# Moving the cross sums, pair sums and MLP results of a recommender tower by one bank of triples

## The chip, the cores and the metric

The kernel runs on 1 core of one Trainium2 chip. The metric is device microseconds of one execution. The engines are named as in the profile: PE is the matrix engine (PEld its weight loads), DVE the vector engine, ACT the scalar engine, POOL the engine that issues the indirect gathers here, SP the one that issues the other DMAs.

## The reference, cut to what matters

26 table rows of 32 values are gathered for each of 2048 tokens, two CIN layers are summed over the 32 values, and the 256 sums go with 16 dense values through a three layer MLP:

```python
e = jnp.stack([tbl_0[ids[:, 0]], ..., tbl_25[ids[:, 25]]], axis=1)   # (2048, 26, 32)
x1 = jnp.einsum('bik,bjk,hij->bhk', e, e, W1) + b1[None, :, None]
x2 = jnp.einsum('bik,bjk,hij->bhk', x1, e, W2) + b2[None, :, None]
z = jnp.sum(jnp.concatenate([x1, x2], axis=1), axis=-1)              # (2048, 256)
h = jnp.concatenate([z, dense_ctx], axis=1)
h = jnp.maximum(h @ W_top1 + b_top1, 0.0)                            # 272 to 512
h = jnp.maximum(h @ W_top2 + b_top2, 0.0)                            # 512 to 256
y = h @ W_top3
```

## The kernel before

The 2048 tokens are 16 tiles of 128. The two layers are rewritten so that for each token only sums of products of three field values ("triples") and of two ("pairs") over the 32 values are wanted; the weights are folded together once, in a start-up phase that ends about 100 us into the span.

**The pipeline of a tile.** POOL gathers 20 of the 26 fields by indirect DMA into `rows` (two buffers; all 26 in the first two tiles). The six small tables are looked up on PE: DVE writes one-hot matrices (`find_rows`, L554 and L561), PE multiplies them with the tables (`look_up`, L658, 40 matmuls for the eight-part tables, 10 for the ten-part one), DVE adds the parts (`add_parts`, L569). DVE transposes the rows (L587) and writes, in two halves, the products of pairs and a block-diagonal copy of the values (`diag` and `pairs`, L605 to L615). PE turns these into triples: a tile has eight banks of triples (`triple_banks`, L720 and L724, four steps of one `acc_first` and one `acc_second` matmul each), and ACT copies each bank from `acc_first` and `acc_second` to `trip1` and `trip2` (L903, L907). There are two accumulators of each, so bank n waits for the copy of bank n-2.

**What is summed from the triples.** `sum_triples` adds 26 products into `acc_z` (L739; the trace shows an f32 product as two matmuls, so 52), and needs all eight banks copied. From the copied `trip2` SP then moves two folded columns (L347, six DMAs) and the pair sums (L350 and L352, eight DMAs, into `gram` and the last column of `trip2`), one DMA after the other, each set of a tile behind the wait for its last copy. `sum_cross` (L748, 6 products) waits for the folded columns (`folded`); `sum_pairs` (L767, L769, L771, 3 products) waits for `gram_ready`, the last of the eight DMAs, and for ACT's copy of the cross sum. ACT copies both sums to `z` (L917, L924). Then come seven MLP results, `mlp_result(r)`: 0 to 3 are the first layer (L790 to L792), 4 and 5 the second (L799), 6 the third (L805). Each is copied by ACT (L931, L935, L940), and results alternate between two accumulators; result 0 waits for both sums, results 1 to 3 for the copy of the one before, results 4 and 5 for the copies of 0 to 3, result 6 for that of 5.

**The order on PE is written by hand**, in `tile` of the PE program. While PE makes the eight banks of a tile, it puts the sums and results of the tile before behind single banks, by the table `MLP_AFTER` and two tests on the bank number:

```python
        MLP_AFTER = {2: 0, 3: 1, 4: 2, 5: 3, 6: 4, BANKS_PER_TILE - 1: 5}
```

So the order was: bank 0, cross sum, bank 1, pair sum, bank 2, look-up of 40, result 0, bank 3, result 1, bank 4, result 2, bank 5, look-up of 10, result 3, bank 6, result 4, bank 7, result 5, sum of triples, result 6. `tile` of the ACT program copies in the same order. Tiles 1 to 13 on PE carry look-ups, the last two none; the first look-ups of all stand behind banks 0 and 1 of tile 1. DVE works one tile ahead of PE: its first half for the next tile waits for bank 3, its second half for bank 7.

Of the kernel before, what the change touches and what calls it, by code (L numbers as in the profile page):

```python
# [12 lines left out]
TOKENS, FIELDS, EMB, DENSE = 2048, 26, 32, 16  # L13
# [11 lines left out]
BANKS_PER_TILE = 2 * BANKS_PER_HALF  # L25
# [74 lines left out]
def build(nc, dense_ctx, ids, tables, w_top1, b_top1, w_top2, b_top2, w_top3, w1, b1, w2, b2, ids_small, rows8, rows10, out):  # L100
    ctx = ExitStack()
    with ctx:
# [3 lines left out]
        def sem(name):  # L106
            return ctx.enter_context(nc.semaphore(name))
# [108 lines left out]
        triples_copied = sem("triples_copied")  # L216
# [12 lines left out]
        z_copied = sem("z_copied")  # L229
# [17 lines left out]

        MLP_AFTER = {2: 0, 3: 1, 4: 2, 5: 3, 6: 4, BANKS_PER_TILE - 1: 5}  # L250
        assert NA == BANKS_PER_TILE + 1


# [19 lines left out]
        def through(i, q, each, more=0):  # L273


            return i * (TILES_PER_BLOCK * each) + (q * each + more)

        def columns(q):

            q %= TILES_PER_BLOCK  # L280
            return slice(P * q, P * (q + 1))
# [6 lines left out]
        def wait_for(eng, semaphore, value):  # L288


            if not isinstance(value, int) or value > 0:
                eng.wait_ge(semaphore, value)
# [347 lines left out]
        def _(pe):  # L640
# [8 lines left out]
            def look_up(i, q, more, group):  # L649

                onehot, num, per, first = ((onehot8, N8, PER8, 0), (onehot10, N10, PER10, SMALL_BLOCKS8))[group]
                pe.wait_ge(onehot_ready, through(i, q, ONEHOTS, more * ONEHOTS + (PER8 if group == 0 else ONEHOTS)))

                wait_for(pe, look_added, through(i, q, 2, 2 * more + group))
                for f in range(num):
                    at = SPLITS * EMB * f
                    for a in range(per):
                        ins = nc.tensor.matmul(  # L658
                            acc_look[:, at:at + SPLITS * EMB], onehot[:, a, f, :],
                            small_parts[:, first + per * f + a].rearrange("p s k -> p (s k)"),  # L660
                            start=(a == 0), stop=(a == per - 1))
                ins.then_inc(look_done, 1)
# [47 lines left out]
            def triple_banks(i, n):  # L710

                half, s = divmod(n, BANKS_PER_HALF)
                if s == 0:

                    pe.wait_ge(half_ready, i * (HALVES * HALF_STEPS) + HALF_STEPS * (half + 1))

                wait_for(pe, triples_copied, i * (2 * BANKS_PER_BLOCK) + 2 * (n - 1))
                for x in range(BANK_STEPS):
                    t = BANK_STEPS * s + x
                    nc.tensor.matmul(  # L720
                        acc_first[n % 2][0:FIRST, FIELDS1 * G * x:FIELDS1 * G * (x + 1)],
                        pairs[half % 2][:, t, 0:FIRST],
                        diag[half % 2][:, t, :, :].rearrange("p j g -> p (j g)"), start=True, stop=True)
                    ins = nc.tensor.matmul(  # L724
                        acc_second[n % 2][0:SECOND, SECOND_FIELDS * G * x:SECOND_FIELDS * G * (x + 1)],
                        pairs[half % 2][:, t, FIRST:COLS],
                        diag[half % 2][:, t, SECOND_FROM:FIELDS1, :].rearrange("p j g -> p (j g)"),
                        start=True, stop=True)
                ins.then_inc(triples_done, 1)

            def sum_triples(i, q):

                cols = columns(q)

                pe.wait_ge(triples_copied, through(i, q + 1, 2 * BANKS_PER_TILE))

                wait_for(pe, z_copied, through(i, q, 2))
                for j in range(FIELDS):
                    nc.tensor.matmul(acc_z[:, cols], weights1[0:FIRST, j, :], trip1[0:FIRST, j, cols],  # L739
                                     start=(j == 0), stop=False)  # L740

            def sum_cross(i, q):

                cols = columns(q)

                pe.wait_ge(folded, through(i, q + 1, 16 * FOLDED * SHARES))
                for c in range(UNFOLDED):
                    ins = nc.tensor.matmul(acc_z[:, cols], weights2[0:FULL, c, :], trip2[0:FULL, c, cols],  # L748
                                           start=False, stop=(c == UNFOLDED - 1))
                ins.then_inc(z_done, 1)  # L750
# [9 lines left out]
            def sum_pairs(i, q):  # L760

                cols = columns(q)

                pe.wait_ge(gram_ready, through(i, q + 1, 16 * NC))

                pe.wait_ge(z_copied, through(i, q, 2, 1))
                nc.tensor.matmul(acc_z[:, columns_first(q)], weights1[0:FIRST, ONE, :], trip1[0:FIRST, ONE, cols],  # L767
                                 start=True, stop=False)
                nc.tensor.matmul(acc_z[:, columns_first(q)], weights2[0:GRAM, SLOT_GRAM, :], gram[0:GRAM, cols],  # L769
                                 start=False, stop=False)  # L770
                nc.tensor.matmul(acc_z[:, columns_first(q)], weights2[0:ALL2, ONE1, :], trip2[0:ALL2, NC, cols],  # L771
                                 start=False, stop=True).then_inc(z_done, 1)
# [36 lines left out]
            def tile(i, q, look=True):  # L809
                for n in range(BANKS_PER_TILE):  # L810
                    triple_banks(i, BANKS_PER_TILE * q + n)
                    if isinstance(i, int) and i == 0 and n < 2:
                        look_up(0, 0, 0, n)
                    if look and n in (LOOK8_AFTER, LOOK10_AFTER):
                        look_up(i, q, 0, int(n == LOOK10_AFTER))
                    if n == 0:
                        sum_cross(i, q - 1)
                    if n == 1:
                        sum_pairs(i, q - 1)
                    if n in MLP_AFTER:  # L820
                        if isinstance(i, int) and MLP_AFTER[n] == 0:

                            pe.wait_ge(ring_emptied, JOBS)
                            pe.wait_ge(dense_w_loaded, 16 * STACK)
                        mlp_result(i, q - 1, MLP_AFTER[n])
                sum_triples(i, q)
                mlp_result(i, q - 1, RESULTS - 1)


            for n in range(BANKS_PER_TILE):  # L830
                triple_banks(0, n)
            weights_by_feature()
            sum_triples(0, 0)
            dense_by_feature()
            tile(0, 1)
            with pe.Fori(1, LAST_BLOCK) as i:
# [10 lines left out]
        def _(act):  # L847
# [78 lines left out]
            def copy_result(i, q, r):  # L926
                cols = columns(q)

                act.wait_ge(mlp_done, through(i, q, RESULTS, r + 1))
                if r < RES1:  # L930
                    ins = nc.scalar.activation(hid1[:, r, cols], acc_mlp[r % 2][:, cols], ACT.Relu,  # L931
                                               bias=bias_top1[:, r:r + 1])
                elif r < RES1 + RES2:
                    m = r - RES1
                    ins = nc.scalar.activation(hid2[:, m, cols], acc_mlp[r % 2][:, cols], ACT.Relu,  # L935
                                               bias=bias_top2[:, m:m + 1])
                else:

                    wait_for(act, y_stored, through(i, q, 16))
                    ins = nc.scalar.copy(y_now[:, cols], acc_mlp[r % 2][0:1, cols])  # L940
                ins.then_inc(mlp_copied, 1)

            def convert_ids(i, q, more):

                buf = (q + more) % 2
                act.wait_ge(ids_int_loaded[buf], i * 16 + 16 * ((q + more) // 2 + 1))

                wait_for(act, onehot_ready, through(i, q, ONEHOTS, ONEHOTS * (more - 1)))
                nc.scalar.copy(ids_half[buf], ids_int[buf]).then_inc(ids_half_ready, 1)

            def tile(i, q, look=True):
                for n in range(BANKS_PER_TILE):
                    if look and n == IDS_AFTER:
                        convert_ids(i, q, 1)
                    copy_triples(i, BANKS_PER_TILE * q + n)
                    if n == 0:
                        copy_second_sum(i, q - 1)
                    if n == 1:
                        copy_first_sum(i, q - 1)
                    if n in MLP_AFTER:  # L960
                        copy_result(i, q - 1, MLP_AFTER[n])
                copy_result(i, q - 1, RESULTS - 1)


# [58 lines left out]
```

## Time and profile before

| | |
|---|---|
| median of 3 runs | 542.03 us (541.34 to 544.45) |
| the profiled execution | 542.52 us, its span 540.8 us |
| PE busy | 482.0 us, 89% of the span |
| DVE, POOL, ACT busy | 68%, 67%, 33% |
| mean granted clock of PE | 0.962 of full speed |
| one tile on PE in the loop (356.77 to 385.10 us) | 28.33 us |

From slice 10 of 40 on, PE is shown as 9 tenths busy or more in every slice. A share of busy time does not say whether the last hundredths are gaps, so the timeline of one tile and the list of waits are the views to read. All times below are microseconds from the start of the span.

### The profile page before, as it was taken

How to read it: one execution, taken by the hardware profiler on the slowest of the kernel's cores; microseconds unless marked ns; L12 is line 12 of the kernel's file. 1: busy time of each engine (PE TensorE's matmuls, PEld its weight loads, DVE VectorE, ACT ScalarE, POOL GpSimd, SP SyncE). 2: the span in 40 equal slices, each digit the busy share in tenths (PEclk: the TensorE clock that was granted, in tenths of full speed). 3: DMA queues.
4: the chain of work that ended last, by engine and by line, in shares of the span. 5: the costliest groups of instructions: out<-in, count | busy, mean ns of one | idle time of the engine just before them, and what ended most of it. 6: DMA issues, size and time to landing. Idle time of an engine off the chain costs nothing.

```text
span 540.8 us, 12359 instructions
## 1 busy us (share of the span) xinstructions
PE 482.0 (89%) x4643; PEld 459.5 (85%) x4643; DVE 367.7 (68%) x1175; ACT 179.9 (33%) x515; POOL 363.3 (67%) x340
## 2 busy tenths in 40 slices
PE   3945555399999999999999999999999999999997
PEld 3525554399999999999999999999999999999996
DVE  5019999878686877869596858686868686748200
ACT  3742632133332424241424242424233332423332
POOL 6777877877777777777777777787778777500000
PEclk9986979599999999999999999999999999999999
DMA  7210015201212120202111121212121212000000
GB/s 211 67 15 12 11 23 129 49 15 20 47 19 47 18 50 12 53 11 42 21 30 33 21 42 20 44 19 44 20 45 18 45 17 49 11 10 5 9 5 3
DMA packets 25032, 18.39 MB, mean 34 GB/s; under 512 B 11024, under 2 KB 22604, under 8 KB 24879
## 3 DMA queue, kind: packets, MB, share of 16 engines
q0 software_dynamic: 10624, 5.46, 9.5%
q1 hardware_dynamic: 14382, 12.61, 7.5%
q8 instruction: 14, 0.23, 0.2%
q14 instruction: 12, 0.09, 0.1%
HBM read 15.48 MB, written 0.01 MB: 29 GB/s over the span
## 4 chain that ended last, share of the span: by engine, by line
PE 47%; SPq 24%; DVE 12%; DMA 6%; issue 5%; POOL 4%; ACT 1%; DVEq 0%
PE acc_first L720 16%; SPq L350 13%; PE acc_second L724 11%; SPq L347 11%; PE acc_look L658 6%; DMA trip<-trip 5%; POOL rows L378 4%; PE acc_mlp L790 3%; PE acc_mlp L799 3%; PE acc_mlp L791 3%; DVE late L466 2%; DVE diag L605 2%; DVE pairs L608 2%; PE acc_z L767 1%; PE acc_z L739 1%
## 5 line engine op out<-in xcount | busy, mean ns | idle before, releaser
L378 POOL DMA_INDIRECT rows<-in_tbl,ids_all x332 | 362.4, 1092 | 104.5 <-issue 102.5
L720 PE MATMUL acc_first<-diag,pairs 128*127 128x108 f32 x1024 | 205.2, 282 | 14.0 <-DVE pairs L615 14.0
L724 PE MATMUL acc_second<-diag,pairs 128*99 128x96 f32 x1024 | 171.8, 250 | 0.0
L720 PEld LDWEIGHTS acc_first<-diag,pairs 128*127 128x127 f32 x1024 | 155.7, 192 | 18.8 <-DVE pairs L615 14.9
L724 PEld LDWEIGHTS acc_second<-diag,pairs 128*99 128x99 f32 x1024 | 134.0, 168 | 0.0
L903 ACT COPY trip<-acc_first 127x432 f32<-127x432 f32 x128 | 66.5, 519 | 157.5 <-PE acc_second L724 157.3
L605 DVE COPY diag<-raw 32x416 f32<-32x416 f32 x128 | 71.5, 559 | 55.0 <-PE acc_second L724 51.7
L739 PE MATMUL acc_z<-trip,weights 127*128 127x128 f32 x832 | 97.1, 277 | 1.0 <-ACT weights L869 1.0
L739 PEld LDWEIGHTS acc_z<-trip,weights 127*128 127x128 f32 x832 | 94.1, 192 | 2.1 <-ACT weights L869 1.2
L608 DVE TENSOR_TENSOR pairs<-raw 128x288 f32<-128x288 f32 (+8 forms) x288 | 71.2, 317 | 0.0
L658 PE MATMUL acc_look<-sums 125*128 125x96 bf16 x700 | 35.9, 210 | 15.3 <-DVE sums L554 15.3
L615 DVE TENSOR_TENSOR pairs<-raw 128x1296 f32<-128x1296 f32 x32 | 47.9, 1497 | 0.0
L658 PEld LDWEIGHTS acc_look<-sums 125*128 125x128 bf16 x700 | 33.9, 100 | 15.6 <-DVE sums L554 15.6
L569 DVE TENSOR_REDUCE rows<-acc_look 128x160 f32<-128x480 f32 (+1 forms) x28 | 12.7, 452 | 47.8 <-PE acc_look L658 47.5
L587 DVE STREAM_TRANSPOSE raw<-rows 128x832 f32<-128x832 f32 x16 | 28.0, 1753 | 23.8 <-DMA rows<-in_tbl,ids_all 23.6
L612 DVE TENSOR_TENSOR pairs<-raw 128x128 f32<-128x128 f32 (+7 forms) x256 | 40.5, 229 | 0.0
L907 ACT COPY trip<-acc_second 99x144 f32<-99x144 f32 x128 | 36.4, 284 | 0.0
L554 DVE TENSOR_SCALAR sums<-sums,row_of 125x640 bf16<-125x640 f16 x112 | 36.0, 390 | 0.1
L799 PE MATMUL acc_mlp<-late,top 128*128 128x128 f32 x256 | 34.6, 279 | 0.5 <-ACT late L931 0.5
L940 ACT COPY y_now<-acc_mlp 1x128 f32<-1x128 f32 x16 | 4.1, 255 | 92.7 <-PE acc_mlp L805 92.7
L931 ACT ACTIVATE late<-acc_mlp,bias_top 128x128 f32<-128x128 f32 x64 | 24.1, 376 | 26.6 <-PE acc_mlp L792 26.6
L799 PEld LDWEIGHTS acc_mlp<-late,top 128*128 128x128 f32 x256 | 31.1, 192 | 0.7 <-ACT late L931 0.7
(97 smaller groups left out, 414.0 us busy)
## 6 DMA issues: line engine op xcount, KB each, us to landing
sums<-in_ids_small SPq DMA_DIRECT2D x15, 375.0 KB
rows<-in_tbl,ids_all POOLq DMA_INDIRECT x332
gram<-trip SPq DMA_DIRECT2D x112, 9.0 KB
pairs<-in_L_rec_W SPq DMA_DIRECT2D x1, 1664.0 KB, 6.8
trip<-trip SPq DMA_DIRECT2D x90, 13.5 KB
top<-in_W_top SPq DMA_DIRECT2D x2, 512.0 KB
sums<-in_rows SPq DMA_DIRECT2D x1, 625.0 KB
w_rows<-in_L_rec_W SPq DMA_DIRECT2D x1, 338.0 KB, 7.5
```

Of the source, the lines that this page charges most:

```text
L347: sp.dma_start(trip2[SECOND:FULL, SHARES * n + x, cols], trip2[FOLD * x:FOLD * (x + 1), UNFOLDED + n, cols]).then_inc(folded, 16)
L350: sp.dma_start(gram[MIXED * c:MIXED * (c + 1), cols], trip2[CROSS:SECOND, c, cols]).then_inc(gram_ready, 16)
L378: nc.gpsimd.indirect_dma_start(out=rows[t % 2][:, EMB * f:EMB * (f + 1)], out_offset=None, in_=tables[f], in_offset=bass.IndirectOffsetOnA ...
L605: nc.vector.tensor_copy(diag[half % 2][lanes, :, 0:FIELDS, g], x[lanes]).then_inc(half_ready, 1)
L608: nc.vector.tensor_tensor(dst[:, :, OFF_AB[d]:OFF_AB[d] + 2 * (NA - d)].rearrange("p t (s l) -> p t s l", s=2), ab[:, :, :, 0:NA - d], ab[ ...
L615: nc.vector.tensor_tensor(dst[:, :, FIRST:FIRST + CROSS].rearrange("p t (a b) -> p t a b", b=NB_), x[:, :, A0:B0].unsqueeze(3).broadcast_t ...
L658: ins = nc.tensor.matmul(acc_look[:, at:at + SPLITS * EMB], onehot[:, a, f, :], small_parts[:, first + per * f + a].rearrange("p s k -> p ...
L720: nc.tensor.matmul(acc_first[n % 2][0:FIRST, FIELDS1 * G * x:FIELDS1 * G * (x + 1)], pairs[half % 2][:, t, 0:FIRST], diag[half % 2][:, t, ...
L724: ins = nc.tensor.matmul(acc_second[n % 2][0:SECOND, SECOND_FIELDS * G * x:SECOND_FIELDS * G * (x + 1)], pairs[half % 2][:, t, FIRST:COLS] ...
L739: nc.tensor.matmul(acc_z[:, cols], weights1[0:FIRST, j, :], trip1[0:FIRST, j, cols], start=(j == 0), stop=False)
L799: ins = nc.tensor.matmul(acc[:, cols], top2[:, k, P * m:P * (m + 1)], hid1[:, k, cols], start=(k == 0), stop=(k == RES1 - 1))
L903: nc.scalar.copy(trip1[0:FIRST, :, tokens].rearrange("p j (t g) -> p t j g", g=G), acc_first[n % 2][0:FIRST, 0:BANK_STEPS * FIELDS1 * G].r ...
```

## The change

The cross sum, the pair sum and results 0 to 4 each stand one bank later: the cross sum behind bank 1, the pair sum behind bank 2 (and behind the look-up of 40 that already stood there), results 0 to 3 behind banks 3 to 6, result 4 behind bank 7. Result 5 is put in the middle of the sum of triples, which is cut into two halves of 13 products. ACT's copies are moved in the same way. The last tile's sums after the loop are as they were. No operation is added or taken away.

```diff
-        MLP_AFTER = {2: 0, 3: 1, 4: 2, 5: 3, 6: 4, BANKS_PER_TILE - 1: 5}
+        CROSS_AFTER, PAIRS_AFTER = 1, 2
+        MLP_AFTER = {3: 0, 4: 1, 5: 2, 6: 3, BANKS_PER_TILE - 1: 4}
+        LATE_RESULT = 5
+        TRIPLES_FIRST = FIELDS // 2
...
-            def sum_triples(i, q):
+            def sum_triples(i, q, lo, hi):
...
-                pe.wait_ge(triples_copied, through(i, q + 1, 2 * BANKS_PER_TILE))
-
-                wait_for(pe, z_copied, through(i, q, 2))
-                for j in range(FIELDS):
+                if lo == 0:
+
+                    pe.wait_ge(triples_copied, through(i, q + 1, 2 * BANKS_PER_TILE))
+
+                    wait_for(pe, z_copied, through(i, q, 2))
+                for j in range(lo, hi):
...
-                    if n == 0:
+                    if n == CROSS_AFTER:
                         sum_cross(i, q - 1)
-                    if n == 1:
+                    if n == PAIRS_AFTER:
                         sum_pairs(i, q - 1)
...
-                sum_triples(i, q)
+                sum_triples(i, q, 0, TRIPLES_FIRST)
+                mlp_result(i, q - 1, LATE_RESULT)
+                sum_triples(i, q, TRIPLES_FIRST, FIELDS)
                 mlp_result(i, q - 1, RESULTS - 1)
...
-                    if n == 0:
+                    if n == CROSS_AFTER:
                         copy_second_sum(i, q - 1)
-                    if n == 1:
+                    if n == PAIRS_AFTER:
                         copy_first_sum(i, q - 1)
                     if n in MLP_AFTER:
                         copy_result(i, q - 1, MLP_AFTER[n])
+                copy_result(i, q - 1, LATE_RESULT)
                 copy_result(i, q - 1, RESULTS - 1)
```

On PE, in the second tile of the loop's body, from bank 0 to result 0. Before (the rest of each bank and of each sum is left out; the words in brackets are the semaphores that the row waits for):

```order
L720 MATMUL acc_first0<-diag0,pairs0 127x108 [waits triples_copied]
...
L748 MATMUL acc_z<-trip2,weights2 128x128 [waits folded]
...
L720 MATMUL acc_first1<-diag0,pairs0 127x108 [waits triples_copied]
...
L767 MATMUL acc_z<-trip1,weights1 128x128 [waits z_copied,gram_ready]
L769 MATMUL acc_z<-gram,weights2 128x128
L771 MATMUL acc_z<-trip2,weights2 128x128
L292 REGISTER_ALU
L720 MATMUL acc_first0<-diag0,pairs0 127x108 [waits triples_copied]
...
L658 MATMUL acc_look<-sums 128x96 [waits look_added]
...
L790 MATMUL acc_mlp0<-late,top1 128x128 [waits mlp_copied,z_copied]
```

The same place in the changed kernel, where line numbers are 3 to 5 higher:

```order
L723 MATMUL acc_first0<-diag0,pairs0 127x108 [waits triples_copied]
...
L723 MATMUL acc_first1<-diag0,pairs0 127x108 [waits triples_copied]
...
L753 MATMUL acc_z<-trip2,weights2 128x128 [waits folded]
...
L723 MATMUL acc_first0<-diag0,pairs0 127x108 [waits triples_copied]
...
L661 MATMUL acc_look<-sums 128x96 [waits look_added]
...
L772 MATMUL acc_z<-trip1,weights1 128x128 [waits z_copied,gram_ready]
L774 MATMUL acc_z<-gram,weights2 128x128
L776 MATMUL acc_z<-trip2,weights2 128x128
L295 REGISTER_ALU
L723 MATMUL acc_first1<-diag0,pairs0 127x108 [waits triples_copied]
...
L795 MATMUL acc_mlp0<-late,top1 128x128 [waits mlp_copied,z_copied]
```

The wait for `gram_ready` now has bank 2 and the look-up of 40 in front of it too, and result 0 has only one bank between it and the pair sum.

On PE, the end of the same tile, behind bank 7. Before:

```order
L799 MATMUL acc_mlp1<-late,top2 128x128 [waits mlp_copied]
L799 MATMUL acc_mlp1<-late,top2 128x128 x3
L735 REGISTER_ALU
L739 MATMUL acc_z<-trip1,weights1 128x128 [waits z_copied,triples_copied]
L739 MATMUL acc_z<-trip1,weights1 128x128 x25
L803 REGISTER_ALU
L805 MATMUL acc_mlp0<-late,top3 1x128 [waits mlp_copied]
```

The same place in the changed kernel:

```order
L804 MATMUL acc_mlp0<-late,top2 128x128 [waits mlp_copied]
L804 MATMUL acc_mlp0<-late,top2 128x128 x3
L740 REGISTER_ALU
L744 MATMUL acc_z<-trip1,weights1 128x128 [waits z_copied,triples_copied]
L744 MATMUL acc_z<-trip1,weights1 128x128 x12
L804 MATMUL acc_mlp1<-late,top2 128x128 [waits mlp_copied]
L804 MATMUL acc_mlp1<-late,top2 128x128 x3
L744 MATMUL acc_z<-trip1,weights1 128x128 x13
L808 REGISTER_ALU
L810 MATMUL acc_mlp0<-late,top3 1x128 [waits mlp_copied]
```

Between bank 7 and the sum of triples stands result 4 in place of result 5, an operation of the same shape, and result 5 stands between the halves.

## Rows read from the trace of the kernel before

**Rows 1.** The page: busy us (share, instructions) of each engine, granted PE clock by slice.

```profile
PE 482.0 (89%) x4643; PEld 459.5 (85%) x4643; DVE 367.7 (68%) x1175; ACT 179.9 (33%) x515; POOL 363.3 (67%) x340
PEclk9986979599999999999999999999999999999999
```

**Rows 2.** Who waited for whom on PE: us in total, times, longest.

```profile
PE acc_look L658 <- DVE sums L554: 15.3, 2, 14.7
PE acc_z L767 <- DMA trip<-trip: 6.1, 14, 0.8
```

**Rows 3.** PE timeline, banks 0 to 2: start, length, line; in brackets idle before.

```profile
336.58 0.33 PE L724 MATMUL acc_second<-diag,pairs 128*99 128x96 f32 x2
336.75 1.53 PE L748 MATMUL acc_z<-trip,weights 126*128 126x128 f32 x12
338.12 0.37 PE L720 MATMUL acc_first<-diag,pairs 128*127 128x108 f32 x2
...
339.53 0.33 PE L724 MATMUL acc_second<-diag,pairs 128*99 128x96 f32 x2
340.11 0.49 PE L767 MATMUL acc_z<-trip,weights 127*128 127x128 f32 x2 [0.25 <-DMA trip<-trip]
340.44 0.39 PE L769 MATMUL acc_z<-gram,weights 126*128 126x128 f32 x2
...
340.88 0.37 PE L720 MATMUL acc_first<-diag,pairs 128*127 128x108 f32 x2
...
342.46 1.86 PE L658 MATMUL acc_look<-sums 125*128 125x96 bf16 x40
344.17 0.45 PE L790 MATMUL acc_mlp<-late,top 128*128 128x128 f32 x2
```

**Rows 4.** PE timeline: the pair sum with the longest and the shortest wait.

```profile
311.89 0.48 PE L767 MATMUL acc_z<-trip,weights 127*128 127x128 f32 x2 [0.80 <-DMA trip<-trip]
...
508.00 0.49 PE L767 MATMUL acc_z<-trip,weights 127*128 127x128 f32 x2 [0.19 <-DMA trip<-trip]
```

**Rows 5.** Chain that ended last, 327 to 341 us: start, length, what.

```profile
328.52 0.74 SPq L347
...
338.19 1.87 DMA trip<-trip
```

**Rows 6.** PE timeline, from the end of bank 7 to the next tile.

```profile
355.82 1.08 PE L799 MATMUL acc_mlp<-late,top 128*128 128x128 f32 x8
356.77 6.07 PE L739 MATMUL acc_z<-trip,weights 127*128 127x128 f32 x52
362.78 0.60 PE L805 MATMUL acc_mlp<-late,top 128*1 128x128 f32 x4
363.30 0.47 PE L720 MATMUL acc_first<-diag,pairs 128*127 128x108 f32 x2
```

**Rows 7.** ACT timeline: copy of the pair sum, last copy of bank 7.

```profile
341.08 0.27 ACT L924 COPY late<-acc_z 128x128 f32<-128x128 f32 x1 [0.48 <-PE acc_z L771]
...
356.44 0.28 ACT L907 COPY trip<-acc_second 99x144 f32<-99x144 f32 x1
```

**Rows 8.** PE timeline in tile 1, where the first look-ups are.

```profile
107.12 2.62 PE L748 MATMUL acc_z<-trip,weights 126*128 126x128 f32 x12
...
111.16 0.59 PE L658 MATMUL acc_look<-sums 125*128 125x96 bf16 x10
...
114.67 1.87 PE L658 MATMUL acc_look<-sums 125*128 125x96 bf16 x40 [0.60 <-DVE sums L554]
```

**Rows 9.** The page's group of gathers (count, busy, mean ns, idle before); the last gather.

```profile
L378 POOL DMA_INDIRECT rows<-in_tbl,ids_all x332 | 362.4, 1092 | 104.5 <-issue 102.5
...
467.19 1.30 POOL L378 DMA_INDIRECT rows<-in_tbl,ids_all  x1 [0.30 <-issue]
```

**Rows 10.** DVE timeline: transpose of the last tile, its first products.

```profile
477.22 1.78 DVE L587 STREAM_TRANSPOSE raw<-rows 128x832 f32<-128x832 f32 x1
486.75 2.28 DVE L605 COPY diag<-raw 32x416 f32<-32x416 f32 x4 [7.75 <-PE acc_second L724]
```

More of the change, by code:

```diff
@@ L832, in _ @@
             weights_by_feature()
-            sum_triples(0, 0)
+            sum_triples(0, 0, 0, FIELDS)
             dense_by_feature()
```

## The prediction

> **What bounds the kernel now.** I read the page first. PE is busy for 482.0 us of the span, every other engine for 68% or less, and from slice 10 on the granted clock stands at 9 tenths or more [rows 1]; so in the loop PE sets the pace at its full clock, and only PE's gaps can be won. The second view is the list of waits. Two things stop PE behind the start-up phase: the first look-ups, which wait for DVE (15.3 us in two waits), and the pair sum on line 767, which waits for a DMA in 14 tiles, 6.1 us in total, 0.8 at most [rows 2]. The third view is the timeline of one tile. Bank 0 and the cross sum run on without a break; then the pair sum stands still until the DMA lands [rows 3]. This happens in each tile from 2 to 15, for 0.19 to 0.80 us [rows 4]. The fourth view, the chain of waits, says why: after the last copy of bank 7 SP issues fourteen DMAs one by one, 0.74 us apart, from 328.52 us on, and the last lands 1.87 us after its issue, at 340.06 [rows 5]. The pair sum starts at 340.11. PE gets there too early, by its own order of work; nothing else in the tile waits as long.
>
> **What the change removes.** The idle time that the list of waits shows is smaller than what the wait costs, because matmuls overlap and their ends are modelled. From one pair of matmuls of line 724 to whatever follows the start-to-start distance is 0.17 us (336.58 to 336.75) [rows 3]. Before the pair sum it is 340.11 - 339.53 = 0.58, so 0.41 us are lost where the row says 0.25 idle. The difference of 0.16 is the overlap and is the same each time: 6.1 + 14 x 0.16 = 8.4 us. Behind the wait PE also starts without a weight load in hand. From the first product of the pair sum to the second it takes 340.44 - 340.11 = 0.33 us, while a product in the cross sum takes (338.12 - 336.75) / 6 = 0.23 [rows 3]. That is 0.10 more, 14 x 0.10 = 1.4 us.
>
> Is the wait gone, or only shorter? Its DMA lands 11.6 us after the last copy of bank 7 (328.5 to 340.06). In the changed order PE passes, from the same copy to the pair sum: the sum of triples (6.0), result 5 (0.95), result 6 (0.5) [rows 6], three banks of 1.6, the cross sum (1.4) and the look-up (1.7) [rows 3], together 15.4 us. It arrives 3.8 us behind the landing; in the two tiles without a look-up it has 13.7 us, 2.1 to spare. The landings move by under a microsecond from tile to tile [rows 4]. So I take the whole wait as gone. The cross sum's DMAs are issued before the pair sum's, and PE now comes to them a bank and result 5 later; it did not wait there before [rows 3].
>
> **What is moved in tile 1.** There the first look-up of 40 is followed by the cross sum, bank 1, the look-up of 10, and then PE waits 0.60 us, by the same correction 0.76, for DVE's next one-hot matrices [rows 8]. DVE can only write those once it has taken up the look-up of 10. Now the cross sum stands behind that look-up. The cross sum ran at half clock there (2.62 us against 1.53 in rows 3; the eighth digit of the granted clock is a 5 in rows 1), and bank 1 takes its place in the slow stretch, so the look-up of 10 comes some 1.2 us earlier and DVE's matrices with it: 113.4 instead of 114.6. PE gets to them, with the cross sum and bank 2 behind the look-up, at about the same time. The pair sum (0.7 us) is then still to be done, so about 0.5 us is won; the bounds are 0 and 0.76.
>
> **What is moved in the other tiles, and what covers it.** The sum of triples needs the copy of bank 7. Before, result 5 covered that copy (355.82 to 356.77), and it was just enough, since the copy ends at 356.72 [rows 6, 7]. Now result 4 stands there, eight matmuls of the same shape, so the cover is equal and the same small stop stays; without a cover it would cost 0.9 us a tile. Result 4 waits for the copy of result 3, as before one bank ahead of it. Result 5 between the two halves of the sum waits for copies that are a bank old, and result 6 has half a sum of triples (3 us) in front of it for the copy of result 5. Leaving `acc_z` open and coming back to it is a step that this trace does not show. Its neighbours are the step from a bank to the cross sum and back, with no loss, and that from the look-up to result 0, whose first product takes longer by some 0.06 us. I take zero, the row of the f32 sums, and keep 2 x 0.06 x 15 = 1.8 us as the other end. Below zero there is nothing, since no wait is taken away at that place. DVE waits for banks 3 and 7, which now end one result earlier in the tile; it can only gain. SP's wait for the last copy and its y stores come in the old order behind PE's. The end after the loop is the old code.
>
> **The sum.** 8.4 + 1.4 + 0.5 = 10.3 us off the profiled execution's own time of 542.52 us: 532.2. That execution stands 0.5 us above the median of the three runs, 542.03. The runs differ, I suppose, mostly by how long these waits were, and without them they should meet at the same end, so I take little off for it: **532.0 us**. In a loop tile the pitch should fall from 28.3 to about 27.7.
>
> **Rivals.** One: **the gathers become the pace.** A gather takes (362.4 + 104.5) / 332 = 1.41 us, 20 of them 28.1 us, which is more than the new pitch of PE. Gathers run ahead now, and nothing on POOL waits for DVE [rows 9]. The last is done at 468.5 and, with a landing as in rows 5, in place at some 470.4. Before, DVE transposed the last tile at 477.22 and then had to wait 7.75 us for PE until 486.75 [rows 10]. With 10.3 us less, and bank 3 ending one first-layer result earlier (five matmuls at 0.11, half a microsecond), that start is at about 475.9, and the transpose, begun at 470.4, ends at 472.2. So DVE will wait for rows in the late tiles, and 3.7 us remain until it is late for PE's bank 3. It decides from there. If the gathers stretched by the 2.3% by which DVE's work is packed closer, 362.4 x 0.023 = 8.3 us, then 4.6 us would come through, less what DVE is ahead of PE: 532 to 537. Against it: a gather's length shows no tie to PE's order, and the rows of the loop have slack. The Trainium skill (SBUF — State Buffer, section Who interferes with whom) says that POOL and the vector engine share a port pair which one of them holds for a whole instruction, so that gathers issued by POOL can starve behind vector copies; by that rule this rival has a mechanism, though what each vector instruction blocks would stay the same per tile, and no row here shows which gather was held by what.
>
> Two: **result 0 waits instead, and the kernel is slower.** Before, PE had 3.3 us between the pair sum and result 0 (340.88 to 344.17); now it has one bank, 1.6. ACT must copy the pair sum in that time, behind its copy of bank 2. The copy ended at 341.35, 0.47 us behind the pair sum [rows 3, 7]. So 1.1 us of cover are left, and the wait begins where ACT is later than that; it outweighs the gain at another 0.7 us a tile. ACT at 2.2 us behind the pair sum would give 15 x (2.2 - 1.6) = 9 us of it back, at 2.8 us 18: 550. Against it: ACT is busy a third of the time, and its copies of bank 2 start while the look-up of 1.7 us runs.
>
> Three: **the wait stays.** The pair sum also waits for ACT's copy of the cross sum. If that, and not the DMA, came last, the move would do nothing: 542. The chain names the DMA, and the cross sum's end lies a whole bank before it [rows 3, 5].
>
> **How the numbers follow.** The forecast has a chance of 0.83, the gathers 0.09, the wait that stays 0.04, result 0 0.04, of which a quarter would end within 0.5% of the time before. The range goes from 530.2 (the whole 0.76 in tile 1, the median's 0.5, and a microsecond for the spread of runs, whose lowest is 0.7 below their median) to 536.0 (1.8 for the return to the open sum, 2.4 for a run as high as 544.45 is above the median); it takes in most of the first rival. A difference of 0.5%, 2.7 us, is about what a measurement of this kernel can tell from none. Faster by more than that: 0.92; within it: 0.05; slower: 0.03.
>
> **What would show it.** In the changed profile the pair sum has no idle time before it, and its first product takes no longer than the next; the loop tile has a pitch of 27.6 to 27.8 us; the last of SP's DMAs lands some 2 to 4 us before the pair sum. PE's busy share goes up by about two hundredths with the same instruction count. DVE shows new waits of 1 to 5 us for gathered rows in the later tiles, and no bank waits for DVE. The sum of triples starts on ACT's copy as before. It is wrong if result 0 or a bank shows idle time on ACT, if a bank waits for products of pairs, if the second half of the sum starts late behind result 5, or if the PE clock falls in the loop.

## The result, and the profile after

The changed kernel takes 533.0 us (median of 6 runs, 531.62 to 533.5) against 541.95 us before on the same chip: a ratio of 0.9825 (95% interval 0.9805 to 0.9845), 9 us less. The forecast was 532.0. The profiled execution is one of 533.36 us, its span 531.6 us. The ratios here and below leave out slow runs, of which there is one in all, 541.18 us in the variant with results 4 and 5 together.

The chain that ended last, first of the kernel before, then of the changed one (shares of the span by engine, SPq being SP's DMA issues):

```profile
PE 47%; SPq 24%; DVE 12%; DMA 6%; issue 5%; POOL 4%; ACT 1%; DVEq 0%
```

```profile
PE 79%; DVE 13%; POOL 5%; issue 2%; DMA 1%; ACT 0%; DVEq 0%
```

Before, a quarter of the chain was SP issuing DMAs: at every pair sum it left PE. Now it stays on PE through the loop. The timeline of one tile on PE shows the same (line numbers are 3 to 5 higher than before; L772 is the pair sum, L795 a first-layer result, L804 results 4 and 5, L744 the sum of triples, L810 result 6):

```profile
329.51 0.60 PE L810 MATMUL acc_mlp<-late,top 128*1 128x128 f32 x4
...
336.27 1.87 PE L661 MATMUL acc_look<-sums 125*128 125x96 bf16 x40
337.98 0.45 PE L772 MATMUL acc_z<-trip,weights 127*128 127x128 f32 x2
338.27 0.39 PE L774 MATMUL acc_z<-gram,weights 126*128 126x128 f32 x2
...
340.29 0.41 PE L795 MATMUL acc_mlp<-late,top 128*128 128x128 f32 x2
...
349.41 1.08 PE L804 MATMUL acc_mlp<-late,top 128*128 128x128 f32 x8
350.36 3.17 PE L744 MATMUL acc_z<-trip,weights 127*128 127x128 f32 x26
353.37 1.06 PE L804 MATMUL acc_mlp<-late,top 128*128 128x128 f32 x8
354.26 3.07 PE L744 MATMUL acc_z<-trip,weights 127*128 127x128 f32 x26
357.26 0.60 PE L810 MATMUL acc_mlp<-late,top 128*1 128x128 f32 x4
```

No row has a bracket with idle time, where [rows 3, 4] had one in every tile. From result 6 to result 6 it is 357.26 - 329.51 = 27.75 us, and every tile with look-ups has that pitch to 0.01 us; before they ran from 28.2 to 28.8. SP's last DMA for that pair sum was issued at 332.27:

```profile
332.27 0.70 SPq L355 DMA_DIRECT2D trip<-trip  x1
```

With the landing of [rows 5], 1.87 us, it is in place at 334.1, 3.8 us before the pair sum starts. (Landings differ: by the waits of [rows 4] one takes up to 0.6 us longer than another.)

**Where the 9 us are.** From tile 1's result 6 to tile 15's it was 134.99 to 528.46 us before and is 135.29 to 519.32 now: 393.47 against 384.03, 9.4 us less. Tile 1 from its first look-up to its result 6 is 0.35 us shorter (31.05 to 30.70), the start-up before it 0.65 us longer, the end 0.1 shorter. Together 9.2 us, as the difference of the two profiled executions (542.52 - 533.36).

### The profile page after: what moved, and what is told of

The parts are those of the page before. It is cut to its first block, busy times and chain, and to the rows that moved or that the text cites. A ratio compares the mean times of both kernels' runs of the same rounds, so it can differ in the third digit from the quotient of the medians.

```text
span 531.6 us, 12359 instructions
## 1 busy us (share of the span) xinstructions
PE 478.1 (90%) x4643; PEld 457.9 (86%) x4643; DVE 370.3 (70%) x1175; ACT 178.1 (33%) x515; POOL 348.5 (66%) x340
## 4 chain that ended last, share of the span: by engine, by line
PE 79%; DVE 13%; POOL 5%; issue 2%; DMA 1%; ACT 0%; DVEq 0%
PE acc_first L723 21%; PE acc_z L744 17%; PE acc_second L727 15%; PE acc_look L661 6%; PE acc_mlp L804 6%; POOL rows L381 5%; PE acc_z L753 4%; PE acc_mlp L795 3%; PE acc_mlp L796 3%; DVE late L469 2%; DVE diag L608 2%; PE acc_mlp L810 2%; DVE pairs L611 2%; DVE pairs L618 1%; DVE sums L557 1%
## 5 line engine op out<-in xcount | busy, mean ns | idle before, releaser
L381 POOL DMA_INDIRECT rows<-in_tbl,ids_all x332 | 347.7, 1047 | 104.7 <-issue 102.6
L608 DVE COPY diag<-raw 32x416 f32<-32x416 f32 x128 | 72.8, 569 | 52.8 <-PE acc_second L727 49.5
L744 PE MATMUL acc_z<-trip,weights 127*128 127x128 f32 x832 | 99.6, 277 | 1.0 <-ACT weights L876 1.0
L744 PEld LDWEIGHTS acc_z<-trip,weights 127*128 127x128 f32 x832 | 95.3, 192 | 2.1 <-ACT weights L876 1.2
L590 DVE STREAM_TRANSPOSE raw<-rows 128x832 f32<-128x832 f32 x16 | 28.2, 1765 | 25.1 <-DMA rows<-in_tbl,ids_all 24.9
L804 PE MATMUL acc_mlp<-late,top 128*128 128x128 f32 x256 | 34.2, 277 | 0.5 <-ACT late L938 0.5
L804 PEld LDWEIGHTS acc_mlp<-late,top 128*128 128x128 f32 x256 | 31.1, 192 | 0.7 <-ACT late L938 0.7
L942 ACT ACTIVATE late<-acc_mlp,bias_top 128x128 f32<-128x128 f32 x32 | 11.7, 367 | 58.6 <-PE acc_mlp L804 58.6
L795 PE MATMUL acc_mlp<-late,top 128*128 128x128 f32 x128 | 27.2, 294 | 0.4 <-ACT late L931 0.4
```

The costliest lines, as they stand in the source:

```text
L381: nc.gpsimd.indirect_dma_start(out=rows[t % 2][:, EMB * f:EMB * (f + 1)], out_offset=None, in_=tables[f], in_offset=bass.IndirectOffsetOnA ...
L608: nc.vector.tensor_copy(diag[half % 2][lanes, :, 0:FIELDS, g], x[lanes]).then_inc(half_ready, 1)
L795: nc.tensor.matmul(acc[:, cols], top1[:, 0, chunk], z[:, 0, cols], start=True, stop=False)
L804: ins = nc.tensor.matmul(acc[:, cols], top2[:, k, P * m:P * (m + 1)], hid1[:, k, cols], start=(k == 0), stop=(k == RES1 - 1))
```

## The experiments

Eight kernels were run. The theory is that the pair sum's wait for SP's row of DMAs is the whole gain, and that the other moves serve only to keep new waits away.

**The changed kernel again**, with its three variants on one chip.

> The changed kernel once more, beside the three variants that follow, as the time they are held against. Every theory expects 532 to 533.5 us.

Measured: 532.44 us, ratio to before 0.9810 (0.9783 to 0.9836). The loop's pitch is 27.75 us again.

**The cross sum back behind bank 0.**

```diff
-        CROSS_AFTER, PAIRS_AFTER = 1, 2
+        CROSS_AFTER, PAIRS_AFTER = 0, 2
```

> The changed kernel with the cross sum back behind bank 0; the pair sum and the results stay where the change put them. Theory: the whole gain comes from the pair sum's wait for its DMA, and the cross sum's move pays nothing in the loop, since its DMAs land long before; it costs only the 0.3 us that tile 1 won. 533.2 us, within 0.3 of the changed kernel. Rival: the cross sum's later place is part of the gain, by giving its own folded columns time; then a wait shows before the cross sum and the time is 535 or more.

Measured: 534.19 us, ratio 0.9832 (0.9808 to 0.9856), 1.7 above the changed kernel on that chip, where 0.3 were expected. The loop does not say so: result 6 of tiles 1 and 15 stand at 136.45 and 520.48 us, 384.03 apart, to the hundredth as in the changed kernel, and no wait stands before the cross sum. The difference lies ahead of it. This is DVE in the start-up, at the transpose of the second tile:

```profile
79.56 1.75 DVE L590 STREAM_TRANSPOSE raw<-rows 128x832 f32<-128x832 f32 x1 [1.28 <-DMA rows<-in_tbl,ids_all]
```

It waits 1.28 us for gathered rows, whose last gather was issued at 77.08 us; in the repeat of the changed kernel that was 74.47 and the transpose started at 78.20 without a wait. Against the repeat, tile 1's result 6 comes 1.7 us later (136.45 against 134.76): 1.4 us of that stand before the first look-up (105.74 against 104.36), and 0.3 us in tile 1, as expected. So the cross sum's later place is worth nothing in the loop, and this execution was late by its gathers. The profile is of one of the five runs; that the others were late by the same cause is not shown.

**Results 4 and 5 both behind bank 7, the sum of triples whole again.**

```diff
-                sum_triples(i, q, 0, TRIPLES_FIRST)
                 mlp_result(i, q - 1, LATE_RESULT)
-                sum_triples(i, q, TRIPLES_FIRST, FIELDS)
+                sum_triples(i, q, 0, FIELDS)
                 mlp_result(i, q - 1, RESULTS - 1)
```

> The changed kernel with results 4 and 5 both behind bank 7, and the sum of triples whole again. Theory: the sum of triples starts late by the copy of bank 7 in each of 15 tiles, 0.03 us of distance and 0.10 us for a first product without a loaded weight; with a second result as cover both go, 15 x 0.13 = 2.0 us: 531.0 us. Rival: result 5 in the middle is needed, as the change has it, or pays by itself: 533 or more.

Measured: 530.36 us, ratio 0.9765 (0.9742 to 0.9789). The theory's size: the pitch is 27.61 us instead of 27.75, in the profile 15 x 0.14 = 2.1 us. PE's timeline at the place:

```profile
346.16 1.98 PE L804 MATMUL acc_mlp<-late,top 128*128 128x128 f32 x16
347.97 5.97 PE L744 MATMUL acc_z<-trip,weights 127*128 127x128 f32 x52
353.87 0.60 PE L810 MATMUL acc_mlp<-late,top 128*1 128x128 f32 x4
```

The sum of triples takes 5.90 us (347.97 to 353.87), where before it took 6.01 [rows 6]: its first product has its weight ready, since two results cover the copy of bank 7 and not one. That is 0.11 of the 0.14 us; the rest is the two results side by side, 1.81 us against 0.95 + 0.89 apart.

**Result 6 between the halves of the sum.**

```diff
-                sum_triples(i, q, 0, TRIPLES_FIRST)
                 mlp_result(i, q - 1, LATE_RESULT)
-                sum_triples(i, q, TRIPLES_FIRST, FIELDS)
+                sum_triples(i, q, 0, TRIPLES_FIRST)
                 mlp_result(i, q - 1, RESULTS - 1)
+                sum_triples(i, q, TRIPLES_FIRST, FIELDS)
```

> Results 4 and 5 behind bank 7, and result 6 between the two halves of the sum of triples, so that the sum's last products and not result 6 stand ahead of bank 0 of the next tile. Theory: bank 0 starts without a loaded weight because result 6 stands ahead of it (0.06 us of distance and 0.10 us for the first product in each of 15 tiles); that goes too: 531.0 - 2.4 = 528.6 us. Rival: the stop at bank 0 belongs to the tile's start (its wait for the products of pairs and the register arithmetic ahead of it) and stays: 531 us, as with the results together.

Measured: 529.81 us, ratio 0.9752 (0.9727 to 0.9777), the same as the one before it, and the same pitch of 27.61. The time went as the rival said, but not for the rival's reason. Weight loads of this kernel (idle before in brackets):

```profile
353.05 0.30 PEld L810 LDWEIGHTS acc_mlp<-late,top 128*1 128x1 f32 x4
353.57 2.98 PEld L744 LDWEIGHTS acc_z<-trip,weights 127*128 127x128 f32 x26 [0.23 <-issue]
```

```profile
356.58 0.37 PE L723 MATMUL acc_first<-diag,pairs 128*127 128x108 f32 x2
356.78 0.33 PE L727 MATMUL acc_second<-diag,pairs 128*99 128x96 f32 x2
```

The stop has moved: bank 0 now starts without it (its first product takes 0.37 us where [rows 6] has 0.47), and the second half of the sum, which has no wait and no register arithmetic ahead of it, pays instead. So it goes with whatever follows result 6, whose weights are one column wide; why is not shown.

**Only the pair sum moved.**

```diff
-                    if n == 1:
+                    if n == 2:
                         sum_pairs(i, q - 1)
...
-                    if n == 1:
+                    if n == 2:
                         copy_first_sum(i, q - 1)
```

> The kernel before with one edit: the pair sum behind bank 2 and its look-up; cross sum and results as before, so result 0 follows the pair sum at once. Theory: the wait for the DMA goes (9.2 us), but result 0 now waits for ACT's copy of the pair sum; after the loop, where the two also stand side by side, that costs 0.58 us (0.51 of distance, 0.07 in the first product), in 15 tiles 8.7 us: 541.5 us, no change to be measured. Rival: moving the pair sum alone brings the gain, and the other moves are idle: 533 us.

Measured: 543.93 us, ratio 1.004 (1.0015 to 1.0065): no gain, and 2.4 us over what was expected. In the loop, from tile 1's result 6 to tile 15's, it is 393.49 us against 393.47 before, so what makes it slower lies outside. PE at the place (L771 ends the pair sum, L790 is result 0):

```profile
343.36 0.39 PE L771 MATMUL acc_z<-trip,weights 117*128 117x128 f32 x2
344.10 0.49 PE L790 MATMUL acc_mlp<-late,top 128*128 128x128 f32 x2 [0.36 <-ACT late L924]
```

0.74 us lie between the two starts where an unhindered step takes 0.23. The pitch is 28.40 us on average, 0.65 over the changed kernel: the whole gain of the pair sum is paid out at result 0. In the two tiles without look-ups it is 26.33 against 25.53, 0.8 more. ACT's copy starts no later there (0.42 us behind the start of L771, 0.43 in the tile shown); why result 0 follows it later is not shown. So the results' move by a bank is needed; without any cover the wait of the prediction's second rival costs the whole gain.

**Two DMAs more on SP, before and after.** The edit, with `spare` a small tile of its own that nothing reads, and 6 in place of 2 in the third of these kernels (SP also waits for `identity` once before its loop, and for the spare DMAs at the very end):

```diff
+                for c in range(2):
+                    at = 8 * (2 * t + c)
+                    sp.dma_start(spare[0:MIXED, at:at + 8], identity[0:MIXED, 0:8]).then_inc(spare_loaded, 16)
                 for c in range(GRAM_FIELDS):
```

> The kernel before with two small spare DMAs more per tile on SP, ahead of the eight of the pair sum. Theory: the pair sum's wait is the end of SP's row of issues, so each issue of 0.74 us goes straight into the time: 14 x 1.48 = 20.7 us, 562.7 us. Rival: the wait ends with something else (the copy of the cross sum, or DMA bandwidth): under 548 us.

Measured: 571.54 us, ratio 1.0527 (1.0474 to 1.058). The idle time before the pair sum went from 6.1 to 25.4 us in the list of waits, 19.3 more, close to the 20.7 expected. The total, 9 us over the forecast, was missed: some 10 us came on top, and they are not idle time. Two tiles with equal waits, on PE:

```profile
268.01 0.48 PE L774 MATMUL acc_z<-trip,weights 127*128 127x128 f32 x2 [1.78 <-DMA trip<-trip]
...
330.69 0.48 PE L774 MATMUL acc_z<-trip,weights 127*128 127x128 f32 x2 [1.75 <-DMA trip<-trip]
```

and the table of stretches (length, busy time of PE, PEld, DVE, ACT, POOL, granted clock, DMA) for these two tiles, then for the bank after each pair sum:

```profile
260.91:292.30 31.39, 29.61 (x289) 28.94 (x288) 21.22 (x68) 9.22 (x26) 23.13 (x23) 0.95 0.15 29
323.62:353.35 29.73, 27.98 (x290) 27.31 (x289) 21.16 (x68) 9.22 (x26) 20.17 (x19) 1.00 0.14 29
```

```profile
268.80:271.80 3.00, 3.00 (x19) 2.99 (x18) 0.00 (x0) 0.27 (x1) 2.24 (x3) 0.50 0.45 110
331.50:333.04 1.54, 1.54 (x19) 1.54 (x18) 0.00 (x0) 0.27 (x1) 1.10 (x2) 1.00 0.56 130
```

After the first wait the granted clock stood at 0.50, the lower of its two levels (1.2 GHz), and the bank took 3.0 us; after the second it stayed at 1.00 (2.4 GHz) and the bank took 1.5. The tile cost 1.7 us more. Of the twelve tiles with look-ups behind tile 1, five are long like that (31.3 to 31.4 us, mean granted clock 0.95), one took 33.58 us (a wait of 2.8 us, clock 0.90), and six stayed at 1.00 (29.7 to 29.8 us).

> The changed kernel with the same two spare DMAs per tile. Theory: its pair sum comes 3.8 us after the landing in tiles with look-ups and 2.1 us after it in the two without, so 1.48 us are hidden: 533 us. Rival: the new place has no room to spare, and SP's issues come through again: up to 553 us.

Measured: 532.5 us, ratio 0.9817 (0.9776 to 0.9858): the two DMAs cost 29 us in the old order and nothing in the new. No wait for the DMA shows at the pair sum.

> The changed kernel with six spare DMAs per tile, 4.44 us more. Theory: the room is used up; 4.44 - 3.84 + 0.1 = 0.7 us in 12 tiles and 4.44 - 2.1 + 0.1 = 2.4 us in two: 13 us more, 546 us, and the pair sum shows its wait for the DMA again. Rival: the room is larger than the trace says (533 us) or smaller (570 us and more).

Measured: 555.31 us, ratio 1.0227 (1.0181 to 1.0274). The wait is back; three of its rows (a tile with look-ups, one without, and the pair sum after the loop):

```profile
231.53 0.49 PE L779 MATMUL acc_z<-trip,weights 127*128 127x128 f32 x2 [0.44 <-DMA trip<-trip]
...
489.02 0.49 PE L779 MATMUL acc_z<-trip,weights 127*128 127x128 f32 x2 [2.17 <-DMA trip<-trip]
...
542.33 0.80 PE L779 MATMUL acc_z<-trip,weights 127*128 127x128 f32 x2 [2.02 <-DMA trip<-trip]
```

The room has the size that was worked out: eight of the twelve tiles with look-ups have a pitch of 28.4 to 28.6, some 0.7 us over 27.75, and the first one without is 2.4 over. The total missed by 9 us on three counts. I had left out the pair sum after the loop, which stands soon behind its DMAs; the end of the span from tile 15's result 6 on is 4.2 us longer here, with a mean granted clock of 0.79. The granted clock fell in two tiles of the loop, one with look-ups and one without (means of 0.95 and 0.94, 1.00 in all others), at 1.6 us of PE's busy time each (29.58 against 27.94 us, 27.41 against 25.78). And in some tiles the wait was longer than worked out, 0.80 to 1.80 us in four with look-ups where the others have 0.44 to 0.61, and 2.45 against 2.17 in the second one without: some 3 us together.

## Why the prediction was right

- **What bounds the kernel.** Right: PE sets the pace, and the pair sum's DMA was the gap. Two DMAs more add 29 us in the old place and none in the new.
- **The wait is gone, not shorter.** Right, with the room as worked out: 3.8 us in the profile after, and the same 3.8 by the six spare DMAs. The page's idle time of 6.1 us was indeed less than the loss; the loop gave back 9.4 us against the 9.8 of the first two terms.
- **The first product's weight (1.4 us).** Mis-sized. The pair sum now stands behind the look-up, and from its first product to the second it takes 338.27 - 337.98 = 0.29 us, against 0.33 with the wait and 0.23 in the stream, so 14 x 0.04 = 0.6 us came of this place (the two tiles without a look-up have 0.25). The prediction itself names this step, 0.06 us behind a look-up, and did not apply it to the pair sum's new place. Result 0, which no longer stands behind the look-up of 40, gave a part that was not forecast: from its first product to its second it took 344.45 - 344.17 = 0.28 us [rows 3] and takes 340.54 - 340.29 = 0.25 now, some 12 x 0.03 = 0.4 us. With the 8.4 us of the waits that is the 9.4 us of the loop; of this term 0.8 us did not come, and result 0 made good half of it. The rows, before and after:

```profile
344.45 0.39 PE L791 MATMUL acc_mlp<-late,top 128*128 128x128 f32 x2
```

```profile
340.54 0.39 PE L796 MATMUL acc_mlp<-late,top 128*128 128x128 f32 x2
```

- **Tile 1 (0.5 us).** 0.35 us in this profile, 0.65 in the repeat: within its bounds. The look-up of 10 comes 6.04 us behind the first look-up instead of 7.22, 1.2 us earlier, as worked out.
- **The cover of bank 7's copy.** Right: equal cover, equal stop. That the stop is real, and worth 2.1 us, the variant with both results behind bank 7 showed. The open sum costs nothing: result 4, both halves and result 5 take 357.26 - 349.41 = 7.85 us, and before, result 5 and the sum took 362.78 - 355.82 = 6.96 [rows 6], to which another result adds 0.9 (half of the 1.81 us that two take in the variant with both together).
- **Result 0 (the second rival).** Right, it does not wait: ACT's copy of the pair sum ends at 339.18, and result 0 starts at 340.29. The 1.1 us between them are the cover that was worked out.

```profile
338.91 0.27 ACT L931 COPY late<-acc_z 128x128 f32<-128x128 f32 x1 [1.74 <-PE acc_z L776]
```

- **The gathers.** The forecast that DVE would wait for rows in late tiles did not come true in the profiled run: its gathers took 347.7 us in all and the last was issued at 453.0, 14 us earlier than in [rows 9]. It came true in others. In the variant with results 4 and 5 together the gathers took 368 us:

```profile
448.16 1.77 DVE L590 STREAM_TRANSPOSE raw<-rows 128x832 f32<-128x832 f32 x1 [7.56 <-DMA rows<-in_tbl,ids_all]
...
476.04 1.77 DVE L590 STREAM_TRANSPOSE raw<-rows 128x832 f32<-128x832 f32 x1 [10.18 <-DMA rows<-in_tbl,ids_all]
```

  PE's pitch stayed at 27.61 us there, so the distance that DVE keeps ahead of PE took it. DVE does wait for rows, as the rival has it, and its price was nil, with waits of up to 10 us.
- **The 1.0 us between 532.0 and 533.0.** The step that took the runs to meet at one end once the waits are gone. The loop does; the start-up differs by up to 1.8 us between profiles (the first look-up starts at 103.92 to 105.74 us); the two latest are those in which DVE waited for gathers of the second tile. Here the start-up was 0.65 us longer, the loop gave 0.4 us less and tile 1 0.15 us less than their terms. How near the total came is in part luck, as the start-up alone differs by more than it missed by.
- **The signs.** Two did not come: the pair sum's first product still takes longer than the next (0.29 against 0.22 us), and PE's busy share rose by about one hundredth and not two (478.1 of 531.6 us against 482.0 of 540.8).

## What to carry to other kernels

Here a consumer on the bounding engine that waited a few tenths of a microsecond for the end of a row of DMAs gained by being put behind work that is there anyway, and what reads its result had to be put back too: moved alone it paid its gain out at the next dependent step. Count the room behind the move in the issues of that row, and remember copies of the same code outside the loop. An order written by hand has further such places: putting two results instead of one over the copy of the last bank gave another 2 us, and is the faster kernel.

## What the runs showed of the hardware that was not expected

A wait of 1.8 us on PE can cost twice that. With equal waits before the pair sum the granted clock stayed at 1.00 in one tile and fell to 0.50 in another, at 1.7 us more for that tile. Which tiles it hits does not follow from the wait alone: one of 1.69 us was followed by the fall, one of 1.86 us was not. None of the waits of up to 0.8 us in [rows 4] did that in the loop, where the granted clock stands at 9 tenths or more.

The longest gathers fall together with DVE's products. In the kernel before, the five gathers of 3.42 to 3.43 us all begin 0.06 to 0.07 us into a run of products of lines 612 and 615. One of the five, on POOL and then on DVE:

```profile
351.35 3.43 POOL L378 DMA_INDIRECT rows<-in_tbl,ids_all  x1 [0.30 <-issue]
```

```profile
351.28 1.25 DVE L612 TENSOR_TENSOR pairs<-raw 128x128 f32<-128x128 f32 x8
352.45 1.51 DVE L615 TENSOR_TENSOR pairs<-raw 128x1296 f32<-128x1296 f32 x1
353.87 0.26 DVE L569 TENSOR_REDUCE rows<-acc_look 128x32 f32<-128x96 f32 x1
```

It ends at 354.78, 0.82 us after the last product; a gather of the page's mean takes 1.09 us [rows 9]. The place alone does not decide it: five others that begin at the same point of such a run took 1.84 to 1.95 us. In the profile of the changed kernel no gather of the loop takes over 2.8 us, but that is one execution: its repeat has one of 3.02, and the same order with two more DMAs has three of 3.43 to 3.44. The Trainium skill (SBUF — State Buffer, section Who interferes with whom) has a vector instruction with two inputs in SBUF contend with GpSimd's reads. The row agrees with that if a gather counts as such a read, which no run here shows; nor did one take the products away.
